# GpSimd instead of VectorE subtracts the parts of the gated state, and the wait on the output moves to the other state's transpose

## The chip, the cores and the metric

The kernel runs on one core of a Trainium2 chip. The time is the device time of one launch in microseconds (us). In the rows below and in the text times are microseconds unless ns is written. The engines are TensorE (PE for matrix products, PEld for the weight loads that go with them), VectorE (DVE), ScalarE (ACT), GpSimd (POOL) and SyncE (SP), which issues the DMAs.

## The reference

Input x is 2 batches of 2048 steps of 512 features, with a condition of 512 features per batch. Four layers follow each other, each added to its input:

- L0, a plain recurrence: `h = tanh(h @ Wh + x_t @ Wx + b)`;
- L1, a softmax over the two batches of the product of condition and input, which scales the input;
- L2, `tanh(x @ W_ih.T + h_term)`;
- L3, a gated recurrence:

```
z = sigmoid([x_t, h] @ Wz + bz);  r = sigmoid([x_t, h] @ Wr + br)
h_cand = tanh([x_t, r * h] @ Wh + bh)
h_new = (1 - z) * h + z * h_cand         # the output of the step
h_next = tanh(h_new @ Wp + bp) every 4th step, else h_new
```

All is fp32. The two recurrences are serial over 2048 steps, with only two rows (the batches) each.

## The kernel before, in words

The 2048 steps are cut into 128 chunks of 16 steps. Iteration i of every engine's program runs L0 on chunk i, L1 and L2 on chunk i - 1 and L3 on chunk i - 2, so that a step of the gated recurrence (state h) and one of the plain recurrence (state l) run side by side. The first three and the last four iterations are written out, the others are a hardware loop. In the last two iterations only the gated recurrence is left.

A step is a fixed order of pieces on each engine; between engines semaphores set the order, within an engine the program's order does. On TensorE a step (`step`, L548) is four pieces: `ps_r` (h times the reset weights), `ps_z` (h times the update weights), `ps_c` (r * h times the candidate weights) and `ps_l` (l times its weights). A product is small in rows and so it is put down as 32 x 4 rows; VectorE transposes it back (L694 for the halves of ps_r and ps_c, L690 for ps_l, ps_z and others). ps_r and ps_c are computed in two halves of columns, n = 0 and n = 1, each with its own semaphore; the inputs come in two halves too (`halved_product`), and half 0 of the inputs is used for three of the eight sub-products before the second half is waited for.

`ps_z` and `ps_l` are computed in bf16 from three parts of the state: the top 16 bits of the fp32 word, the top 16 bits of the rest, and those of the rest of that. So the state has to be subtracted twice: part 1 = part 0 - top(part 0), part 2 = part 1 - top(part 1). For l this is GpSimd's work (`split`, L379 and L383), for h VectorE's (`split_state`, L753 and L757). `h_parts_ready` then lets TensorE begin ps_z.

The chain of a step is: ps_r, transposes (L694), `r_tanh` (L902), `rh` (L778), ps_c, transposes (L694), tanh (L920), and the scan (L822) that forms the new state from the tanh, from `scan_mul` (L917) and from the kept part `scan_add` (L814). The last two depend on ps_z by its transpose (L690), `z_pre` (L740) and `z_tanh` (L914). State h lies in `h_even` or `h_odd` in turn; every fourth step writes `h_pre`, which goes through a propagation product ps_p and a tanh (L931) into `h_odd`. The words of a state are 3 apart, since the scan writes three words for each element; the parts lie in the words between.

GpSimd also adds each new state to the input (`output`, L372, tile y, semaphore `y_ready`). The scan of a step overwrites the state of two steps before, so VectorE must not run it before the output of that step has been read: VectorE waits for `y_ready` once in every step, ahead of the transpose of the first half of ps_r, which waits for its product as well. GpSimd has in addition L1's and L2's elementwise work in steps 0 to 2, 4, 5, 8 and 9 of a chunk (qx, qx_half, qx_sum, shifted, denom, weight, x2, mid_pre, x3_new).

After every second step TensorE's program branches back (`pair_of_steps`), and after every fourth it runs the propagation product and one product of the middle layers.

Of the kernel before, what the change touches and what calls it, by code (L numbers as in the profile page):

```python
# [39 lines left out]
STEPS = QUAD // B  # L40
ROWS = STEPS * B
CHUNKS = T // STEPS
PROP = 4
LAG = 2
# [9 lines left out]
def cond_resid_kernel(nc, xT, condT, w_rnn_x, w_rnn_h, b_rnn, w_ih, w_hh, b_ih, b_hh,  # L54
# [5 lines left out]
    with ctx:  # L60
# [288 lines left out]
        def _(pool):  # L349
# [16 lines left out]
            def output(i, u):  # L366
# [4 lines left out]
                rows = slice(B * u, B * (u + 1))  # L371
                tt(y[:, :, rows], x3[:, :, rows], part(h, 0), ALU.add).then_inc(y_ready, 1)  # L372

            def split(i, u):


                t = STEPS * i + u
                pool.wait_ge(l_state_done, t + 1)
                tt(l_state[:, :, 1, :], l_state[:, :, 0, :], top_halves(l_state[:, :, 0, :]), ALU.subtract).then_inc(l_rest_done, 1)  # L379
                pool.wait_ge(l_rest_done, t + 1)  # L380
                if rnn_runs(i, u + 1):
                    pool.wait_ge(l_seeded, t + 2)
                tt(l_state[:, :, 2, :], l_state[:, :, 1, :], top_halves(l_state[:, :, 1, :]), ALU.subtract).then_inc(l_ready, 1)  # L383
# [4 lines left out]
            def iteration(i):  # L388
# [2 lines left out]

                    after(pool, stored, 16 * (i - LAG))
                for u in range(STEPS):
                    if gru and u > 0:
                        output(i, u - 1)
                    if mid and u == 5:
                        pool.wait_ge(expd_done, i)
                        tt(denom[:, :], by_step(expd[:, :])[:, :, 0], by_step(expd[:, :])[:, :, 1], ALU.add).then_inc(denom_done, 1)
# [274 lines left out]
        def _(dve):  # L673
# [15 lines left out]
            def transposed(tile, psum):  # L689
                return nc.vector.transpose(tile, psum[:, 0:P])  # L690
# [40 lines left out]
            rnn_input_rows(1)  # L731
            dve.wait_ge(states_set, 1)

            def rnn_T(i, u):

                dve.wait_ge(l_product, STEPS * i + u + 1)
                transposed(flat(l_T[:, :, :]), ps_l).then_inc(l_T_done, 1)

            def summed_parts(tile, rows):
# [4 lines left out]
                dve.wait_ge(l_T_done, STEPS * i + u + 1)  # L744
                summed_parts(l_pre, l_T[:, :, 0:PARTS * B].rearrange("p k (q b) -> p k b q", b=B)).then_inc(l_pre_done, 1)

            def split_state(i, u):


                t = STEPS * (i - LAG) + u  # L750
                h = entering(u)
                dve.wait_ge(state_ready[1], t + AHEAD)
                tt(part(h, 1), part(h, 0), part_top(h, 0), ALU.subtract).then_inc(h_rest_done, 1)  # L753
                if rnn_behind(i, u):
                    rnn_T(i, u - 1)
                dve.wait_ge(h_rest_done, t + 1)
                tt(part(h, 2), part(h, 1), part_top(h, 1), ALU.subtract).then_inc(h_parts_ready, 1)  # L757

            def iteration(i):
                rnn, mid, gru, proj = running(i)  # L760
                for u in range(STEPS):
                    t = STEPS * (i - LAG) + u
                    if gru:
                        split_state(i, u)

                    if rnn_behind(i, u) and not gru:
                        rnn_T(i, u - 1)
                        rnn_pre(i, u - 1)
                    if gru:

                        after(dve, y_ready, t - 1)
                        transpose_piece(0, r_product, ps_r, R_AT, r_T, r_T_done, t + 1)
                        if rnn_behind(i, u):
                            rnn_pre(i, u - 1)
                        transpose_piece(1, r_product, ps_r, R_AT, r_T, r_T_done, t + 1)
                        for n, k in enumerate(PIECES):
                            dve.wait_ge(r_tanh_done[n], t + 1)
                            nc.vector.scalar_tensor_tensor(rh[:, k, :], r_tanh[:, k, :], 1.0, part(entering(u), 0, k), ALU.add, ALU.mult).then_inc(rh_ready[n], 1)  # L778

                        dve.wait_ge(z_product, t + 1)  # L780
                        transposed(flat(z_T[:, :, :]), ps_z).then_inc(z_T_done, 1)
                        dve.wait_ge(z_T_done, t + 1)
                        summed_parts(z_pre, z_T[:, :, 0:PARTS * B].rearrange("p k (b q) -> p k b q", b=B)).then_inc(z_pre_done, 1)
# [203 lines left out]
```

## Time and profile before

| | |
|---|---|
| median of 3 runs | 8024.46 us (8020.84 to 8026.06) |
| the profiled execution | 8022.06 us, span 8020.0 us |
| TensorE | products 7833.1 us busy (98%), weight loads 7272.5 us (91%) |
| VectorE | 5797.7 us (72%), 32189 instructions |
| ScalarE | 4387.8 us (55%) |
| GpSimd | 1875.3 us (23%), 8458 instructions |
| DMA | 13 GB/s over the span |

TensorE's clock is granted in full in all but the first slices of the span. The busy time of products is modelled and overlaps short waits, so a product engine at 98% may still stand waiting between pieces; the starts of the weight loads in the timeline show that.

### The profile page before, as it was taken

To read this page: it belongs to the slowest core of one execution; us is meant where nothing else is said; L and a number is where in the kernel's file an instruction comes from. 1 tells how busy PE (TensorE), PEld (TensorE's weight loads), DVE (VectorE), ACT (ScalarE), POOL (GpSimd) and SP (SyncE) were. 2 spreads that over 40 slices of the span, in tenths; PEclk is the share of its full clock that TensorE was granted. 3 is DMA by queue.
4 is the path that set the end of the run, shared out by engine and by line. 5 is a ranking of instruction groups with operands and counts; after the bars stand their busy time and mean duration, and the time that the engine had idled before them with its cause. 6 is when DMAs were issued, how large, how long until landed. Compare 5 with 4: busy or idle time off the path is not lost.

```text
span 8020.0 us, 1075499 instructions
## 1 busy us (share of the span) xinstructions
PE 7833.1 (98%) x488504; PEld 7272.5 (91%) x488504; DVE 5797.7 (72%) x32189; ACT 4387.8 (55%) x26367; POOL 1875.3 (23%) x8458
## 2 busy tenths in 40 slices
PE   6999999999999999999999999999999999999998
PEld 5999999999999999999999999999999999999987
DVE  4777777777777777777777777777777777777766
ACT  2555555555555555555555555555555555555554
POOL 2222222222222222222222222222222222222221
PEclk7999999999999999999999999999999999999999
DMA  2000000000000000000000000000000000000000
GB/s 72 11 11 13 12 11 11 13 12 11 11 14 11 11 11 14 11 11 11 14 11 11 12 13 11 11 12 13 11 11 12 13 11 11 13 12 11 11 11 9
DMA packets 151746, 105.04 MB, mean 13 GB/s; under 512 B 17025, under 2 KB 150529, under 8 KB 150529
## 3 DMA queue, kind: packets, MB, share of 16 engines
q1 hardware_dynamic: 151680, 104.21, 4.2%
q8 instruction: 36, 0.59, 0.0%
q14 instruction: 30, 0.24, 0.0%
HBM read 62.20 MB, written 41.94 MB: 13 GB/s over the span
## 4 chain that ended last, share of the span: by engine, by line
PE 97%; DVE 1%; issue 1%; ACT 0%; POOL 0%; DMA 0%; SPq 0%; POOLq 0%; DVEq 0%
PE ps_r L487 25%; PE ps_c L487 24%; PE ps_l L476 18%; PE ps_z L476 17%; PE ps_mid L454 7%; PE ps_p L465 6%; DVE p_T L690 1%; ACT h_odd L931 0%; DVE ps_c L694 0%; DVE l_T L690 0%; POOL l_state L379 0%; POOL l_state L383 0%; DMA rnn_h<-w_rnn_h 0%; ACT l_state L873 0%; DVE l_pre L740 0%
## 5 line engine op out<-in xcount | busy, mean ns | idle before, releaser
L487 PE MATMUL ps_c<-c_h,rh 128*2 128x64 f32 x131072 | 2235.1, 219 | 14.3 <-issue 12.1
L487 PEld LDWEIGHTS ps_c<-c_h,rh 128*2 128x2 f32 x131072 | 1843.2, 84 | 116.0 <-issue 14.1
L902 ACT ACTIVATE r_tanh<-ps_r 128x4 f32<-128x4 f32 x4096 | 709.6, 173 | 2221.9 <-DVE ps_r L694 2216.4
L476 PE MATMUL ps_l<-rnn_h_parts,l_state 128*6 128x128 bf16 x98304 | 1798.6, 220 | 51.5 <-POOL l_state L383 47.0
L694 DVE STREAM_TRANSPOSE ps_r<-ps_r 128x64 f32<-128x64 f32 x4096 | 1079.3, 265 | 701.5 <-PE ps_r L487 635.3
L476 PEld LDWEIGHTS ps_l<-rnn_h_parts,l_state 128*6 128x6 bf16 x98304 | 1518.6, 86 | 70.8 <-ACT ps_l L841 51.1
L487 PE MATMUL ps_r<-r_h,h_odd 128*2 128x64 f32 x65536 | 1125.1, 219 | 87.2 <-ACT h_odd L931 82.4
L379 POOL TENSOR_TENSOR l_state<-l_state 128x8 f32<-128x8 f32 x2048 | 412.9, 202 | 3261.7 <-ACT l_state L873 3261.7
L694 DVE STREAM_TRANSPOSE ps_c<-ps_c 128x64 f32<-128x64 f32 x4096 | 1052.8, 262 | 161.6 <-PE ps_c L487 40.4
L487 PE MATMUL ps_r<-r_h,h_even 128*2 128x64 f32 x65536 | 1152.0, 219 | 13.4 <-DVE h_even L822 8.0
L487 PEld LDWEIGHTS ps_r<-r_h,h_odd 128*2 128x2 f32 x65536 | 942.7, 85 | 243.0 <-ACT h_odd L931 98.3
L487 PEld LDWEIGHTS ps_r<-r_h,h_even 128*2 128x2 f32 x65536 | 944.8, 84 | 88.3 <-DVE h_even L822 30.4
L920 ACT ACTIVATE scan_add<-ps_c 128x4 f32<-128x4 f32 x4096 | 719.9, 176 | 312.3 <-DVE ps_c L694 223.7
L476 PE MATMUL ps_z<-z_h_parts,h_even 128*6 128x128 bf16 x49152 | 883.2, 219 | 1.1 <-issue 1.1
L476 PE MATMUL ps_z<-z_h_parts,h_odd 128*6 128x128 bf16 x49152 | 878.7, 219 | 1.0 <-issue 1.0
L476 PEld LDWEIGHTS ps_z<-z_h_parts,h_even 128*6 128x6 bf16 x49152 | 745.6, 86 | 1.3 <-issue 1.3
L476 PEld LDWEIGHTS ps_z<-z_h_parts,h_odd 128*6 128x6 bf16 x49152 | 742.3, 86 | 1.2 <-issue 1.2
L690 DVE STREAM_TRANSPOSE l_T<-ps_l 128x128 f32<-128x128 f32 x2048 | 648.7, 317 | 71.2 <-PE ps_l L476 63.1
L690 DVE STREAM_TRANSPOSE z_T<-ps_z 128x128 f32<-128x128 f32 x2048 | 648.7, 317 | 32.6 <-PE ps_z L476 30.5
L841 ACT ACTIVATE ps_z<-gates_seeds 128x128 f32<-128x128 f32 x2048 | 575.7, 281 | 151.8 <-DVE z_T L690 31.0
L844 ACT ACTIVATE ps_r<-gates_seeds 128x128 f32<-128x128 f32 x2048 | 556.4, 272 | 16.8 <-DMA gates_seeds<-gates_spill 12.1
L931 ACT ACTIVATE h_odd<-p_T 128x4 f32<-128x4 f32 x1022 | 154.8, 199 | 749.0 <-DVE p_T L690 749.0
(101 smaller groups left out, 10046.5 us busy)
## 6 DMA issues: line engine op xcount, KB each, us to landing
gates_spill<-gates_rows SPq DMA_DIRECT2D x128, 192.0 KB, 1.9
gates_seeds<-gates_spill SPq DMA_DIRECT2D x512, 32.0 KB
x_next<-xT SPq DMA_DIRECT2D x128, 64.0 KB, 1.8
x_mid<-xT SPq DMA_DIRECT2D x128, 64.0 KB, 1.8
rnn_spill<-rnn_rows SPq DMA_DIRECT2D x128, 64.0 KB, 1.6
rnn_seeds<-rnn_spill SPq DMA_DIRECT2D x512, 16.0 KB
gates_seeds<-gates_spill SPq DMA_DIRECT2D x512, 16.0 KB
y_out<-y SPq DMA_DIRECT2D x128, 64.0 KB, 1.6
```

The lines of the kernel that those rows point to most:

```text
L379: tt(l_state[:, :, 1, :], l_state[:, :, 0, :], top_halves(l_state[:, :, 0, :]), ALU.subtract).then_inc(l_rest_done, 1)
L454: last = nc.tensor.matmul(psum[QUAD * j:QUAD * j + rows, 0:width], stationary(k), weights(k, j), start=(k == 0), stop=(k == KT - 1))
L465: last = nc.tensor.matmul(psum[QUAD * j:QUAD * j + B, 0:P], stationary(k), w[:, k, P * j:P * (j + 1)], start=False, stop=(k == KT - 1), sk ...
L476: last = nc.tensor.matmul(psum[QUAD * j:QUAD * j + PARTS * B, 0:P], state_parts(k), w_parts[:, k, j, q, :], start=False, stop=(k == KT - 1 ...
L487: last = nc.tensor.matmul(pair[QUAD * j:QUAD * j + B, n, at:at + W], stationary(k), w[:, k, P * j + W * n:P * j + W * (n + 1)], start=Fals ...
L690: return nc.vector.transpose(tile, psum[:, 0:P])
L694: nc.vector.transpose(pieces[n].rearrange("p k r -> p (k r)"), pair[:, n, at:at + W]).then_inc(T_done[n], 1)
L841: return nc.scalar.activation(psum[:, 0:P], rows, ACT.Copy)
L844: return nc.scalar.activation(pair[:, :, at:at + W], rows.rearrange("p (h n) -> p h n", h=2), ACT.Copy)
L902: nc.scalar.activation(r_tanh[:, k, :], r_T[n][:, :, 0:B], ACT.Tanh, scale=0.5).then_inc(r_tanh_done[n], 1)
L920: nc.scalar.activation(scan_add[:, k, :, 0], c_T[n][:, :, 0:B], ACT.Tanh).then_inc((c_and_kept_done, c_tanh_high_done)[n], 1)
L931: nc.scalar.activation(part(h_odd, 0, k), p_T[:, k, 0:B], ACT.Tanh).then_inc(state_ready[n], 1)
```

## The change

VectorE's `split_state` goes to GpSimd. There it stands ahead of the output of the step before, except in the first step of a propagation group, in which the output stays first. The wait on `y_ready` goes from the transpose of ps_r to the transpose of ps_l, or stays where no ps_l is transposed in the step. The arithmetic is the same.

```diff
@@ GpSimd @@
+            def split_state(i, u):
+                t = STEPS * (i - LAG) + u
+                h = entering(u)
+                pool.wait_ge(state_ready[1], t + AHEAD)
+                tt(part(h, 1), part(h, 0), part_top(h, 0), ALU.subtract).then_inc(h_rest_done, 1)
+                pool.wait_ge(h_rest_done, t + 1)
+                tt(part(h, 2), part(h, 1), part_top(h, 1), ALU.subtract).then_inc(h_parts_ready, 1)
...
                 for u in range(STEPS):
-                    if gru and u > 0:
-                        output(i, u - 1)
+                    if gru:
+                        if u > 0 and u % PROP == 0:
+                            output(i, u - 1)
+                        split_state(i, u)
+                        if u % PROP:
+                            output(i, u - 1)
@@ VectorE @@
-            def rnn_T(i, u):
+            def rnn_T(i, u, gru=False):
                 dve.wait_ge(l_product, STEPS * i + u + 1)
+                if gru:
+                    after(dve, y_ready, STEPS * (i - LAG) + u)
                 transposed(flat(l_T[:, :, :]), ps_l).then_inc(l_T_done, 1)
...
-            def split_state(i, u):
-                t = STEPS * (i - LAG) + u
-                h = entering(u)
-                dve.wait_ge(state_ready[1], t + AHEAD)
-                tt(part(h, 1), part(h, 0), part_top(h, 0), ALU.subtract).then_inc(h_rest_done, 1)
-                if rnn_behind(i, u):
-                    rnn_T(i, u - 1)
-                dve.wait_ge(h_rest_done, t + 1)
-                tt(part(h, 2), part(h, 1), part_top(h, 1), ALU.subtract).then_inc(h_parts_ready, 1)
...
-                    if gru:
-                        split_state(i, u)
-
-                    if rnn_behind(i, u) and not gru:
-                        rnn_T(i, u - 1)
-                        rnn_pre(i, u - 1)
-                    if gru:
-
-                        after(dve, y_ready, t - 1)
+                    if rnn_behind(i, u):
+                        rnn_T(i, u - 1, gru)
+                        if not gru:
+                            rnn_pre(i, u - 1)
+                    elif gru:
+                        after(dve, y_ready, t - 1)
+                    if gru:
                         transpose_piece(0, r_product, ps_r, R_AT, r_T, r_T_done, t + 1)
```

## Rows read from the trace of the kernel before

**Rows 1.** The page's part on the chain that ended last, shares by engine.

```profile
PE 97%; DVE 1%; issue 1%; ACT 0%; POOL 0%; DMA 0%; SPq 0%; POOLq 0%; DVEq 0%
```

**Rows 2.** Groups by line: shapes, count; busy us, mean ns; idle before, releaser.

```profile
L379 POOL TENSOR_TENSOR l_state<-l_state 128x8 f32<-128x8 f32 x2048 | 412.9, 202 | 3261.7 <-ACT l_state L873 3261.7
```

**Rows 3.** Timeline, position 1: start, length, engine, line, operation, tiles, count, [idle].

```profile
4006.84 0.40 DVE L822 TENSOR_TENSOR_SCAN h_even<-scan_mul,scan_add 128x12 f32<-128x12 f32 x2
...
4007.08 0.89 PEld L487 LDWEIGHTS ps_r<-r_h,h_even 128*2 128x2 f32 x64
...
4007.31 0.21 POOL L372 TENSOR_TENSOR y<-x,h_even 128x8 f32<-128x8 f32 x1 [0.95 <-DVE h_even L822]
...
4007.92 0.72 PEld L476 LDWEIGHTS ps_z<-z_h_parts,h_even 128*6 128x6 bf16 x48
4007.96 0.27 DVE L694 STREAM_TRANSPOSE ps_r<-ps_r 128x64 f32<-128x64 f32 x1 [0.21 <-PE ps_r L487]
...
4008.13 0.15 DVE L740 TENSOR_REDUCE l_pre<-l_T 128x8 f32<-128x24 f32 x1
4008.22 0.27 DVE L694 STREAM_TRANSPOSE ps_r<-ps_r 128x64 f32<-128x64 f32 x1
...
4008.46 0.43 DVE L778 SCALAR_TENSOR_TENSOR rh<-r_tanh,h_even 128x4 f32<-128x4 f32 x2
...
4008.68 0.89 PEld L487 LDWEIGHTS ps_c<-c_h,rh 128*2 128x2 f32 x64
...
4009.49 0.27 DVE L694 STREAM_TRANSPOSE ps_c<-ps_c 128x64 f32<-128x64 f32 x1
4009.52 0.72 PEld L476 LDWEIGHTS ps_l<-rnn_h_parts,l_state 128*6 128x6 bf16 x48
...
4010.00 0.18 DVE L822 TENSOR_TENSOR_SCAN h_odd<-scan_mul,scan_add 128x12 f32<-128x12 f32 x1
...
4010.35 0.89 PEld L487 LDWEIGHTS ps_r<-r_h,h_odd 128*2 128x2 f32 x64
```

**Rows 4.** Timeline, end of position 2 and start of position 3.

```profile
4012.47 0.32 POOL L413 TENSOR_TENSOR qx_half<-qx 128x64 f32<-128x64 f32 x1
...
4012.76 0.27 DVE L694 STREAM_TRANSPOSE ps_c<-ps_c 128x64 f32<-128x64 f32 x1
...
4012.87 0.25 POOL L416 TENSOR_TENSOR qx_sum<-qx_half 128x32 f32<-128x32 f32 x1
4012.94 0.21 ACT L917 ACTIVATE scan_mul<-z_tanh 128x8 f32<-128x8 f32 x1
...
4013.06 0.18 ACT L920 ACTIVATE scan_add<-ps_c 128x4 f32<-128x4 f32 x1
...
4013.27 0.52 DVE L822 TENSOR_TENSOR_SCAN h_even<-scan_mul,scan_add 128x12 f32<-128x12 f32 x2
...
4013.51 0.90 PEld L487 LDWEIGHTS ps_r<-r_h,h_even 128*2 128x2 f32 x64
...
4014.36 0.72 PEld L476 LDWEIGHTS ps_z<-z_h_parts,h_even 128*6 128x6 bf16 x48
```

**Rows 5.** Timeline, position 7: the candidate's first transpose, scan_mul and the tanh.

```profile
4030.70 0.27 DVE L694 STREAM_TRANSPOSE ps_c<-ps_c 128x64 f32<-128x64 f32 x1
...
4030.93 0.21 ACT L917 ACTIVATE scan_mul<-z_tanh 128x8 f32<-128x8 f32 x1
...
4031.04 0.47 ACT L920 ACTIVATE scan_add<-ps_c 128x4 f32<-128x4 f32 x2
```

**Rows 6.** Timeline, start of position 6.

```profile
4025.48 0.21 POOL L372 TENSOR_TENSOR y<-x,h_odd 128x8 f32<-128x8 f32 x1
...
4025.96 0.72 PEld L476 LDWEIGHTS ps_z<-z_h_parts,h_odd 128*6 128x6 bf16 x48
```

**Rows 7.** Timeline of GpSimd, then of VectorE, end of position 8.

```profile
4036.26 0.43 POOL L432 TENSOR_TENSOR mid_pre<-mid_T,h_term 128x32 f32<-128x32 f32 x2
...
4036.49 0.25 DVE L822 TENSOR_TENSOR_SCAN h_even<-scan_mul,scan_add 128x12 f32<-128x12 f32 x1
```

## The prediction

> **What bounds the kernel now.** I read the chain that ended last first: it is TensorE for 97% of the span [rows 1]. That alone is no verdict, because a TensorE that waits a few hundredths at each hand-over still looks busy. So I then read the timeline of one chunk, chunk after chunk being alike. A chunk has 16 steps; I call them positions 0 to 15. A step has four TensorE pieces: ps_r, ps_z, ps_c, ps_l. The times are read in position 1 to 3 of the chunk at 4003. In position 1 the weight loads of the four begin at 4007.08, 4007.92, 4008.68 and 4009.52, and the next ps_r at 4010.35 [rows 3]. A ps_r or ps_c piece takes 0.84 to the next piece where nothing holds that one (4007.08 to .92, 4008.68 to 4009.52); ps_z, and ps_l which has as many loads, about 0.65 (the row of 0.72 less the time of its last load), which makes 2.98 of 3.27. The rest is waiting, at three kinds of place.
>
> (a) ps_c waits for rh. TensorE could follow ps_z at about 4008.57 and ps_c starts at 4008.68, which is 0.05 after the first of the two rh is through (4008.46 plus 0.17; the row's 0.43 spans two). Its way there is: transpose of the first half of ps_r at 4007.96, r_tanh, rh at 4008.46.
>
> (b) After an even position, ps_r waits for the first scan: in position 2 the scans start at 4013.27, one lasts 0.18, and ps_r follows 0.06 later at 4013.51 [rows 4], 3.16 after its last start.
>
> (c) After positions 1, 5, 9 and 13 TensorE branches back; ps_r comes 0.83 after ps_l (4009.52 to 4010.35), of which ps_l takes 0.65. There TensorE itself is what is late: the first scan was over at 4010.18, 0.17 before ps_r [rows 3].
>
> **The part that removes a wait.** The transpose of the first half of ps_r carries two waits, r_product and y_ready. It starts 0.88 after its piece's first load (4007.08 to 4007.96). The transpose of the first half of ps_c has one wait, the same shape, the same number and order of matmuls before it, and starts 0.81 after (4008.68 to 4009.49) [rows 3]. y_ready was satisfied long before, so I put the 0.07 down to handling a second wait. The change moves y_ready to the l_T transpose. That one has VectorE idle behind it (0.21 before the ps_r transpose, in that row's brackets), and can pay 0.07 for nothing; what it signals is consumed by l_pre, which comes after the ps_r transpose anyway.
>
> Follow the 0.07. The ps_r transpose goes to 4007.89; rh to 4008.39. The second ps_r transpose (4008.22) does not move: it starts 1.14 after ps_r's first load, as late as its product allows, so VectorE is free again at about 4008.39 (a 64-column transpose lets the next instruction start 0.17 later: 4007.96 to 4008.13). ps_c starts at 4008.61 or .62; ps_z's loads are out by 4008.57, so TensorE can take it. Gain at ps_c 0.065. The second rh doesn't move, ps_c now catches up with it and loses about 0.01: ps_l gains 0.05.
>
> What is late next decides by position. *Positions 1 and 13* (TensorE late, place c): the next ps_r moves by the whole 0.05; the scan, 0.17 early, doesn't object. *Positions 2, 10, 14* (place b): the scan needs two things, the tanh of ps_c and the kept part from z. The transpose at 4012.76 (0.27) is through at 4013.03 and the tanh starts 4013.06; but ScalarE's scan_mul, which depends on z, starts at 4012.94, and the tanh cannot follow sooner than 0.11 behind it. That 0.11 is shown in position 7, where the transpose was through at 4030.97 and the tanh still starts only at 4031.04, behind scan_mul at 4030.93 [rows 5]. So the z chain is level with the c chain to 0.01, z's own start does not move, and these positions gain 0.004, in round numbers nothing. *Positions 0, 4, 8, 12*: VectorE has an extra piece of work between z_pre and the ps_c transpose, which hangs on z; nothing gained. This is the important finding: the removed 0.07 is worth its price only in positions whose end is TensorE's.
>
> **The part that moves the subtractions.** VectorE loses two instructions a step, at a time when it idles afterwards; worth nothing. GpSimd gets two, and ps_z waits for them. GpSimd starts its y output 0.07 after the second scan (scans end 4007.24, y 4007.31 [rows 3]). Take that as the start of the first subtraction. Length 0.205 each, from the same shape on the same engine, 202 ns with packed parts [rows 2]; between two dependent GpSimd instructions 0.08 (4012.47 plus 0.32 to 4012.87) [rows 4]; from a semaphore to TensorE 0.05 (rh to ps_c). Together: y's old start + 0.205 + 0.08 + 0.205 + 0.055 = +0.545. Position 1: 4007.86 against ps_z at 4007.92: covered with 0.06. Position 3: the scans end 4013.79, so y's place is 4013.86, and 4013.86 + 0.545 = 4014.405 against 4014.36 [rows 4]: 0.045 late. But the ps_c of the position before was earlier by 0.05, and its second scan with it, where VectorE is free for it: after positions 10 and 14 the lateness is 0.00. In position 2 GpSimd's qx_sum lies beside VectorE's work, so there I count half of the 0.05: position 3 starts z about 0.03 late, and by the z chain its propagation too: +0.03. Position 11: 0. Position 7: its scan comes early enough, ps_r is no longer held up: -0.01. The two output adds move behind the subtractions and are needed a step later only; of the group's first position the output stays ahead, with over 1 us of room.
>
> *Positions 5 and 6*: the second scan of position 5 is held up by the 128x128 multiplication on GpSimd and ends near 4025.40; y 4025.48, ps_z 4025.96 [rows 6]. With the sum above ps_z comes at 4026.025, +0.06, and no earlier ps_c helps since the scan's end is GpSimd's. What position 5 gains is lost in the wait. Both together +0.06. *Position 9*: the second scan of position 8 lasts 0.25 (4036.49) because GpSimd's fourth mid_pre began before it (two of them fill 4036.26 to 4036.69) and holds it [rows 7]; 0.05 earlier it starts ahead of that one and takes 0.18. Then ps_r isn't held up any more and ps_c comes 0.11, ps_l 0.10 sooner: -0.10. In *position 15* TensorE's instructions come in fits; the removed wait is worth between 0 and 0.07, I take 0.02.
>
> The Trainium skill bears on that hold-up: *GPSIMD Engine Reference*, section 1, Specifications, says GpSimd shares its SBUF interfaces with VectorE, with contention for VectorE instructions with two SBUF inputs. The trace agrees: 0.25 against 0.18 for the scan [rows 7]. By this rule the change itself adds no hold-up, since subtractions and output lie beside transposes and a reduction.
>
> **Sum** for a chunk: positions 1 and 13 -0.10; 9 -0.10; 2, 10, 14 -0.01; 3 +0.03; 5 and 6 +0.06; 7 -0.01; 15 -0.02; the others 0: -0.15. 126 chunks run both recurrences: -19 us. In the last 31 steps l is over, the double wait stays, and the subtractions cost about 0.05 in some 23 of them: +1. So -18 from the profiled execution's 8022.1 (span 8020.0): 8004. The median of the runs shown is 2.4 above that execution: 8006.
>
> **Bounds of what the trace doesn't show.** The subtraction on GpSimd with stride 3 and a 2-byte operand: from 0.20 [rows 2] to 0.25 (qx_sum, 128x32, four times the data [rows 4]). At 0.25 the +0.545 is 0.09 larger: positions 3, 6, 11 +0.09 each, 2, 7, 9, 14 +0.05 each (their cover is 0.03 to 0.04), 10 +0.02: 0.49 x 126 = +62 against the -18, or 8068. I take 0.205, since shape and number of elements are those of the 202 ns row. The second wait: between 0 (both are looked at together) and 0.07. The second scans: if each came 0.05 earlier with no hold-up, positions 3 and 6 cost nothing, and with 0.07 in position 15 the sum is -0.29 x 126 = -37.
>
> **Rivals.** (A) The forecast: half of the gain is blocked by z. (B) *z does not bind, every step gains its 0.05 to 0.07*: 16 x 0.06 x 126 = -121, 7904. For it: the waits on ps_c in every step. Against it: tanh 0.11 behind scan_mul in position 7 and 0.12 in position 2. Partly true it is the bound above, -37, near 7987. (C) *Slower: the z product waits for GpSimd.* One mechanism: each nanosecond by which a subtraction is longer counts twice in ps_z's start in positions 3, 6, 11, and in more positions once 0.03 to 0.06 of cover is used up. Break-even is near 23 ns per subtraction (0.23 each). I price it at 0.235, 0.06 more in z: 3 x 0.06 and 4 x 0.02 make 0.26 x 126 = +33, so 8024 - 18 + 33 = 8039. For it: nothing in the trace has this operand pattern. Against: y, which reads the state with the same stride of 3, takes 0.21 [rows 3]. The Trainium skill (*GPSIMD Engine Reference*, section 4.1, Engine selection) advises against two-input elementwise work on GpSimd, about 2x slower; as an estimate from that page this would take the time above 8068. The trace doesn't agree for so small a tile: 202 ns, against the 0.18 of one VectorE scan row. (D) *The change doesn't do what it says: the second wait costs nothing*, and the 0.07 is something else in how ps_r is made ready. Then only costs are left: positions 3, 7, 11 +0.05 each, 6 +0.06: +0.21 x 126 + 1 = +28, 8052. Against it: two pieces alike but for the wait. The Trainium skill says in *VectorE: DVE Perf Modes*, section Rules for kernel authors, to minimize the count of instructions "not sems"; by that rule this rival would be the case. The 0.07 between 0.88 and 0.81 speaks against the rule here.
>
> **How the numbers follow.** What a measurement of this kernel can tell from no change is about 0.2%, 16 us: faster means below 8008. A has 0.55, B in its partial form 0.15 (in its full form 0.02), C 0.18, D 0.10. A's own range is 7992 to 8020, so a little over half of it (0.30) is faster and the rest the same. Faster: 0.30 + 0.17 = 0.47; slower (above 8040): most of D, half of C, 0.17; same 0.36. The range takes in partial B and C: 7976 to 8050.
>
> **What would show it.** Right: the first ps_r transpose 0.81 behind ps_r's load; two GpSimd subtractions of 0.20 that start 0.07 behind the second scan; ps_c 1.54 after ps_r where it was 1.60; step lengths 0.05 down in positions 1 and 13, 0.10 in 9, unchanged in 2, 10, 14, the pair 5 and 6 up by 0.06, position 3 up by 0.03. Wrong: 0.88 still there (D), subtractions of 0.23 or more (C), even positions shorter by 0.04 (B), or a VectorE instruction that lengthens beside the moved ones.

## The result and the profile after

| | before | after |
|---|---|---|
| median of 6 runs each | 8024.8 us (8020.84 to 8028.45) | 7990.16 us (7987.43 to 7993.47) |
| the profiled execution | 8022.06 us, span 8020.0 | 7989.61 us, span 7987.6 |
| granted clock, mean of the span | 0.995 | 0.994 |

The ratio is 0.9957 with a 95% interval of 0.9944 to 0.997: 34.6 us or 0.43% faster. The forecast was 8006, within 7976 to 8050; the result lies inside, 16 us under the forecast, and on its "faster" side.

The first line of the page on busy time, of after:

```profile
PE 7801.6 (98%) x488504; PEld 7284.0 (91%) x488504; DVE 5405.1 (68%) x28093; ACT 4425.1 (55%) x26367; POOL 2660.4 (33%) x12554
```

VectorE has lost 4096 instructions and GpSimd has gained as many. The chain of waits after reads as [rows 1] does, TensorE 97%. It cannot tell what changed. No transpose got longer beside the moved work: one of 128 columns takes 0.317 and one of 64 columns 0.265, before and after.

The groups of the moved subtractions, after (line, operation, shapes, count; busy us, mean ns; idle time before and what ended it). They answer to [rows 2]:

```profile
L380 POOL TENSOR_TENSOR h_odd<-h_odd 128x8 f32<-128x8 f32 x1024 | 212.6, 208 | 1067.0 <-ACT h_odd L934 505.7 <-DVE h_odd L825 371.2 <-DMA y_out<-y 175.3
L380 POOL TENSOR_TENSOR h_even<-h_even 128x8 f32<-128x8 f32 x1024 | 212.3, 207 | 1017.6 <-DVE h_even L825 1006.7
L382 POOL TENSOR_TENSOR h_odd<-h_odd 128x8 f32<-128x8 f32 x1024 | 211.2, 206 | 80.1
```

Two things are to be seen here: 207 ns, as costed; and in the first row the last releaser, a DMA. On h_odd, 175 us of the subtraction's idle time end with the store of y. No step of the prediction has it.

Position 1, timeline of after, which answers to [rows 3] (start, length, engine, line, operation, tiles, count, [idle before]):

```profile
3809.78 0.39 DVE L825 TENSOR_TENSOR_SCAN h_even<-scan_mul,scan_add 128x12 f32<-128x12 f32 x2
...
3810.02 0.89 PEld L501 LDWEIGHTS ps_r<-r_h,h_even 128*2 128x2 f32 x64 [0.17 <-DVE h_even L825]
...
3810.26 0.21 POOL L380 TENSOR_TENSOR h_even<-h_even 128x8 f32<-128x8 f32 x1 [0.98 <-DVE h_even L825]
3810.54 0.20 POOL L382 TENSOR_TENSOR h_even<-h_even 128x8 f32<-128x8 f32 x1
3810.70 0.21 POOL L372 TENSOR_TENSOR y<-x,h_even 128x8 f32<-128x8 f32 x1
3810.83 0.27 DVE L708 STREAM_TRANSPOSE ps_r<-ps_r 128x64 f32<-128x64 f32 x1 [0.34 <-PE ps_r L501]
3810.86 0.72 PEld L490 LDWEIGHTS ps_z<-z_h_parts,h_even 128*6 128x6 bf16 x48
...
3811.55 0.92 PEld L501 LDWEIGHTS ps_c<-c_h,rh 128*2 128x2 f32 x64
...
3812.42 0.72 PEld L490 LDWEIGHTS ps_l<-rnn_h_parts,l_state 128*6 128x6 bf16 x48
```

ps_r to its first transpose is 0.81 (3810.02 to 3810.83), it was 0.88. ps_c comes 1.53 after ps_r, it was 1.60; ps_l 2.40, it was 2.44. ps_z comes 0.84 after ps_r as before: the subtractions are covered here.

I then measured each position in the trace's records: the time from ps_r's first load to the next one, as the mean of 122 chunks, in us. Those are the chunks from the third on that lie in the hardware loop.

| position | before | after | change | predicted |
|---|---|---|---|---|
| 1, 13 | 3.276, 3.274 | 3.231, 3.234 | -0.044, -0.041 | -0.05 each |
| 9 | 3.334 | 3.287 | -0.047 | -0.10 |
| 2, 10, 14 | 3.157, 3.157, 3.158 | 3.138, 3.138, 3.144 | -0.019, -0.019, -0.014 | -0.01 in all |
| 3 | 4.909 | 4.872 | -0.037 | +0.03 |
| 5 and 6 | 6.583 | 6.580 | -0.003 | +0.06 |
| 7 | 4.947 | 4.921 | -0.025 | -0.01 |
| 11 | 6.309 | 6.271 | -0.038 | 0 |
| 15 | 5.933 | 5.897 | -0.036 | -0.02 |
| 0 | 3.412 | 3.494 | +0.081 | 0 |
| 4, 8, 12 | 3.281, 3.179, 3.642 | 3.283, 3.178, 3.643 | +0.002, -0.002, +0.001 | 0 |
| chunk | 61.552 | 61.311 | -0.241 | -0.15 |

-0.241 a chunk is -30 us in 126 chunks. The two traces differ by 32.4. Of that, -4.6 lie in a single chunk, the first one behind the hardware loop: it takes 70.6 before and 66.0 after, and 66.0 to 69.7 in the traces of the experiments. No run says why it varies, so this part isn't put down to the change.

The one position that lost, position 0, timeline of after:

```profile
3805.37 0.35 SPq L343 DMA_DIRECT2D y_out<-y  x1
...
3806.29 0.30 ACT L934 ACTIVATE h_odd<-p_T 128x4 f32<-128x4 f32 x2 [1.62 <-DVE p_T L704]
...
3806.59 1.00 PEld L501 LDWEIGHTS ps_r<-r_h,h_odd 128*2 128x2 f32 x64
...
3807.09 0.21 POOL L380 TENSOR_TENSOR h_odd<-h_odd 128x8 f32<-128x8 f32 x1 [1.38 <-DMA y_out<-y]
...
3807.63 0.66 PEld L490 LDWEIGHTS ps_z<-z_h_parts,h_odd 128*6 128x6 bf16 x48
```

The state is there at 3806.59 at the latest, when ps_r begins; the subtraction starts 0.50 after that, released by a DMA. The head of a chunk on GpSimd has a wait on `stored`, so that y is not overwritten before its store is through. It stood ahead of an output that had time; now the subtraction stands behind it, and ps_z behind that.

Position 3, end of the position before it and its start, timeline of after, which answers to [rows 4]:

```profile
3815.84 0.21 ACT L920 ACTIVATE scan_mul<-z_tanh 128x8 f32<-128x8 f32 x1
...
3815.96 0.48 ACT L923 ACTIVATE scan_add<-ps_c 128x4 f32<-128x4 f32 x2
...
3816.15 0.50 DVE L825 TENSOR_TENSOR_SCAN h_even<-scan_mul,scan_add 128x12 f32<-128x12 f32 x2
...
3816.39 0.89 PEld L501 LDWEIGHTS ps_r<-r_h,h_even 128*2 128x2 f32 x64
...
3817.27 0.67 PEld L490 LDWEIGHTS ps_z<-z_h_parts,h_even 128*6 128x6 bf16 x48
...
3818.18 0.32 DVE L704 STREAM_TRANSPOSE z_T<-ps_z 128x128 f32<-128x128 f32 x1
```

ps_z comes 0.88 after ps_r where it was 0.85 [rows 4], late as forecast. But z's transpose comes 1.79 after ps_r, as early as before (medians 1.799 before, 1.791 after). The lateness has gone between the two. And the scan starts 0.19 behind the tanh (3815.96 to 3816.15), where it was 0.21 [rows 4].

### The profile page after: what moved, and what is told of

Read it like the earlier page. It is cut to its first block, busy times and chain, and to the rows that moved or that the text cites. A ratio compares the mean times of both kernels' runs of the same rounds, so it can differ in the third digit from the quotient of the medians.

```text
span 7987.6 us, 1075868 instructions
## 1 busy us (share of the span) xinstructions
PE 7801.6 (98%) x488504; PEld 7284.0 (91%) x488504; DVE 5405.1 (68%) x28093; ACT 4425.1 (55%) x26367; POOL 2660.4 (33%) x12554
## 4 chain that ended last, share of the span: by engine, by line
PE 97%; DVE 1%; issue 1%; ACT 0%; POOL 0%; DMA 0%; SPq 0%; POOLq 0%; DVEq 0%
PE ps_r L501 26%; PE ps_c L501 23%; PE ps_l L490 18%; PE ps_z L490 17%; PE ps_mid L468 7%; PE ps_p L479 6%; DVE p_T L704 1%; ACT h_odd L934 0%; DVE ps_c L708 0%; DVE l_T L704 0%; DMA rnn_h<-w_rnn_h 0%; POOL l_state L389 0%; POOL l_state L393 0%; ACT l_state L876 0%; DVE l_pre L756 0%
## 5 line engine op out<-in xcount | busy, mean ns | idle before, releaser
L501 PEld LDWEIGHTS ps_c<-c_h,rh 128*2 128x2 f32 x131072 | 1908.3, 84 | 27.2 <-issue 11.7
L389 POOL TENSOR_TENSOR l_state<-l_state 128x8 f32<-128x8 f32 x2048 | 415.3, 203 | 1534.8 <-ACT l_state L876 1534.7
L923 ACT ACTIVATE scan_add<-ps_c 128x4 f32<-128x4 f32 x4096 | 699.4, 171 | 284.4 <-DVE ps_c L708 76.0
L490 PEld LDWEIGHTS ps_z<-z_h_parts,h_odd 128*6 128x6 bf16 x49152 | 722.6, 86 | 15.0 <-POOL h_odd L382 8.0
L490 PEld LDWEIGHTS ps_z<-z_h_parts,h_even 128*6 128x6 bf16 x49152 | 720.7, 86 | 3.4 <-issue 1.6
L704 DVE STREAM_TRANSPOSE l_T<-ps_l 128x128 f32<-128x128 f32 x2048 | 627.6, 306 | 138.7 <-PE ps_l L490 101.2
L393 POOL TENSOR_TENSOR l_state<-l_state 128x8 f32<-128x8 f32 x2048 | 416.2, 203 | 553.7 <-ACT ps_l L844 542.1
```

Source lines behind the costliest of these rows:

```text
L490: last = nc.tensor.matmul(psum[QUAD * j:QUAD * j + PARTS * B, 0:P], state_parts(k), w_parts[:, k, j, q, :], start=False, stop=(k == KT - 1 ...
L501: last = nc.tensor.matmul(pair[QUAD * j:QUAD * j + B, n, at:at + W], stationary(k), w[:, k, P * j + W * n:P * j + W * (n + 1)], start=Fals ...
L923: nc.scalar.activation(scan_add[:, k, :, 0], c_T[n][:, :, 0:B], ACT.Tanh).then_inc((c_and_kept_done, c_tanh_high_done)[n], 1)
```

## The experiments

Four theories were at stake beside the rivals of the prediction; the expectations name others where they use them. *N, second wait*: handling any second wait costs the 0.07, as the prediction had it. *O, order*: the 0.07 is paid only where the wait that comes last in time is also written last, directly ahead of the instruction, as r_product is before the change. *S, store*: position 0's loss is the wait on `stored`. *Z*: even positions gain only what ScalarE's scan_mul leaves. Each ratio stands against the kernel before, run beside the experiment.

**e1, the wait on the store later.**

```diff
-                if gru:
-                    after(pool, stored, 16 * (i - LAG))
...
                         split_state(i, u)
+                        if u == 0:
+                            after(pool, stored, 16 * (i - LAG))
```

> The changed kernel with one line moved: GpSimd's wait on the store of the last chunk's y goes from the head of the chunk to behind the first step's subtractions. Theory S (in position 0 GpSimd stands at that wait when the state is ready, and ps_z waits for it): the first subtraction of position 0 starts 0.07 behind its state as in all others, ps_z of position 0 comes 0.84 to 0.95 after ps_r instead of 1.07, position 0 is shorter by about 0.08, and the time falls by 126 x 0.08 = 10 us, to about 7980. Rival F (the late start there is the branch back and the fetch of instructions on GpSimd): nothing moves, 7990.

Measured 7978.95 us (7977.43 to 7981.85), ratio 0.9943 [0.9929, 0.9956]. Position 0 takes 3.406, as before the change (3.412). The timeline of e1 there:

```profile
3798.93 1.02 PEld L500 LDWEIGHTS ps_r<-r_h,h_odd 128*2 128x2 f32 x64
3799.02 0.20 POOL L380 TENSOR_TENSOR h_odd<-h_odd 128x8 f32<-128x8 f32 x1 [0.80 <-ACT h_odd L933]
```

S holds: the subtraction starts 0.09 behind ps_r's load, not 0.50, and its releaser is the state's activation. One moved line avoids this loss of 11 us.

**e2, only the wait moved**: the kernel before, VectorE subtracts, and y_ready is waited for at the transpose of ps_l.

```diff
                 if rnn_behind(i, u):
-                    rnn_T(i, u - 1)
+                    rnn_T(i, u - 1, True)     # waits for y_ready there
...
-                        after(dve, y_ready, t - 1)
+                        if not rnn_behind(i, u):
+                            after(dve, y_ready, t - 1)
```

> The kernel before, with only the wait on y_ready moved to the transpose of ps_l; VectorE still subtracts the parts. Theory W (the whole gain is the wait; the subtractions on GpSimd only cost or are covered): the first transpose of ps_r starts 0.81 after ps_r's loads instead of 0.88, positions 1 and 13 are 0.05 shorter, 2, 10 and 14 0.02 to 0.03, and the time is that of the changed kernel without its late subtraction in position 0 and with 0.06 less in position 6: 7965 to 7980. Rival V (part of the gain is VectorE's freed time): 8000 to 8015.

Measured 7981.08 us (7979.54 to 7984.46), 0.9945 [0.9932, 0.9959]. That is 1 us above the range expected under theory W and far from rival V's. The move of the wait alone brings more than the whole change. Position 6 was expected to be 0.06 shorter; it stays as long as in after (3.340 against 3.339), since the transpose of ps_l with both its waits stands between VectorE's two subtractions there.

**e3, only the subtractions moved**: the kernel after, y_ready waited for at the transpose of ps_r again.

```diff
-                if gru:
-                    after(dve, y_ready, STEPS * (i - LAG) + u)
...
+                        after(dve, y_ready, t - 1)
                         transpose_piece(0, r_product, ps_r, R_AT, r_T, r_T_done, t + 1)
```

> The changed kernel, but the wait on y_ready stays at the first transpose of ps_r as before; GpSimd subtracts the parts. Theory W: no gain is left, ps_c starts 1.60 after ps_r again, and the costs of the move stand alone: position 0 +0.08, position 6 +0.02 to 0.06, positions 3, 7 and 11 0 to +0.05: 8024 + 126 x (0.10 to 0.25), 8037 to 8055. Rival V: a part of the gain stays, below 8020.

Measured 7990.89 us (7990.12 to 7996.19), 0.9959 [0.9945, 0.9972]: the expectation was wrong. Both waits are written where they were before the change, and the transpose still comes at 0.81. The time alone would fit rival V, that VectorE's freed time brings the gain; e2 rules that out, and e8 will, since VectorE still subtracts in both. The timeline of e3, position 2:

```profile
3811.45 0.89 PEld L501 LDWEIGHTS ps_r<-r_h,h_odd 128*2 128x2 f32 x64
...
3812.27 0.27 DVE L708 STREAM_TRANSPOSE ps_r<-ps_r 128x64 f32<-128x64 f32 x1 [0.37 <-PE ps_r L501]
```

The records of single waits, event by event, tell why, and the timeline doesn't have them. Before, the transpose carried the wait on y_ready, and r_product stood in an event instruction of its own ahead of it: semaphore at 0.787 after ps_r's load, event instruction at 0.814, transpose at 0.881. In e3 the wait on y_ready rides on a register instruction that stands ahead of the transpose, issued during the transpose of ps_l, and the transpose carries r_product alone: 24 ns from semaphore to start. So what costs is not that there are two waits, but which of them is handled apart. That made theory O.

**e4, a second wait where there was none**: the kernel after with y_ready at the first transpose of ps_c.

```diff
+                        after(dve, y_ready, t - 1)
                         transpose_piece(0, c_product, ps_c, C_AT, c_T, c_T_done, t + 1)
```

> The changed kernel with one more wait, on the y_ready count that is satisfied long before, at the first transpose of ps_c. If a second wait on a VectorE instruction costs 0.07 by itself: this transpose starts 0.88 (plus about 0.02 of its product's own delay) after ps_c's loads instead of 0.84, i.e. 0.05 to 0.07 later than in the changed kernel; the tanh of ps_c and the scan then follow about 0.05 later, and even positions are 0.02 to 0.04 longer (c binds again by 0.03): 7990 + 2016 steps x 0.02, near 8025. If the 0.07 was something else than the wait: same transposes, 7990.

Measured 8030.67 us (8029.09 to 8035.49), 1.0007 [0.9998, 1.0016], 40 us above after. The timeline of e4, position 2:

```profile
3830.57 0.92 PEld L501 LDWEIGHTS ps_c<-c_h,rh 128*2 128x2 f32 x64
...
3831.48 0.27 DVE L708 STREAM_TRANSPOSE ps_c<-ps_c 128x64 f32<-128x64 f32 x1
```

0.91 from ps_c's load to its transpose. In medians the transpose goes from 2.374 to 2.445 after ps_r (+0.071), and steps 2, 3, 6, 10, 11 and 14 are 0.045 to 0.051 longer than in after. The satisfied wait costs the same 0.071 on another transpose.

**e8, the two waits swapped**: the kernel before, and nothing but the order of the waits.

```diff
-                        after(dve, y_ready, t - 1)
-                        transpose_piece(0, r_product, ...)
+                        dve.wait_ge(r_product[0], t + 1)
+                        after(dve, y_ready, t - 1)
+                        nc.vector.transpose(r_T[0]..., ps_r[:, 0, R_AT:R_AT + W]).then_inc(r_T_done[0], 1)
```

> The kernel before, in which only the order of the two waits at the first transpose of ps_r is swapped in the program: first r_product, then y_ready. VectorE still subtracts, nothing is moved. Theory O (the 0.07 comes from which of the two waits gets an instruction of its own: before, it is the late one, r_product; swapped, it is y_ready, long satisfied, and the transpose itself carries r_product): the transpose starts 0.81 after ps_r's loads, and the time is that of the wait moved alone, 7981, or a little less, since l_T keeps one wait and ps_z of position 6 comes 0.05 earlier: 7970 to 7983. Rival N (two waits on one instruction cost 0.07 in any order): 8025.

Measured 7977.41 us (7975.06 to 7979.64), 0.994 [0.9926, 0.9953]: 47 us from the order of two lines, 13 more than from the change. The timeline of e8, position 1, VectorE still subtracting:

```profile
3802.21 0.89 PEld L487 LDWEIGHTS ps_r<-r_h,h_even 128*2 128x2 f32 x64
...
3802.41 0.17 DVE L753 TENSOR_TENSOR h_even<-h_even 128x8 f32<-128x8 f32 x1
...
3803.02 0.27 DVE L773 STREAM_TRANSPOSE ps_r<-ps_r 128x64 f32<-128x64 f32 x1
...
3803.74 0.92 PEld L487 LDWEIGHTS ps_c<-c_h,rh 128*2 128x2 f32 x64
```

0.81 and 1.53, the two times of after, with both waits ahead of the transpose. O holds, N doesn't. In its records r_product is now on the transpose and y_ready in the event instruction. Position 0 alone keeps a late transpose (1.02 after ps_r's load, 0.93 in after): there a register instruction stands between the two waits, r_product rides on it at 0.94, and so the late wait is the one apart again.

**e10, e4 with the order turned round**: c_product first, then y_ready.

```diff
+                        dve.wait_ge(c_product[0], t + 1)
+                        after(dve, y_ready, t - 1)
+                        nc.vector.transpose(c_T[0]..., ps_c[:, 0, C_AT:C_AT + W]).then_inc(c_T_done[0], 1)
```

> The changed kernel with the additional, long satisfied wait at the first transpose of ps_c, as in the run with a second wait there (8031), but with c_product first in the program and y_ready second. Theory O: y_ready gets the instruction of its own and runs while VectorE waits anyway, the transpose starts 0.84 after ps_c's loads as in the changed kernel, time 7988 to 7994. Theory N (any second wait costs): 8031.

Measured 7991.59 us (7990.98 to 7994.06), 0.9962 [0.9949, 0.9975], the time of after. The timeline of e10, position 3:

```profile
3830.02 0.92 PEld L501 LDWEIGHTS ps_c<-c_h,rh 128*2 128x2 f32 x64
...
3830.86 0.27 DVE L816 STREAM_TRANSPOSE ps_c<-ps_c 128x64 f32<-128x64 f32 x1
```

0.84, against 0.91 in e4. The same pair of waits costs 39 to 40 us in one order and nothing in the other.

**e7, the output first**: e1 with y ahead of the subtractions from the third step of a chunk on.

```diff
-                        if u > 0 and u % PROP == 0:
+                        if u > 1:
                             output(i, u - 1)
                         split_state(i, u)
```

> The kernel with GpSimd's subtractions and the later wait for the store (7979), in which from the third step of a chunk on the output stands ahead of the subtractions. They start about 0.25 later in 10 of 16 steps. If a late ps_z costs what it is late less 0.045 that TensorE's matmuls make up: in positions 2, 10 and 14 ps_z's loads begin near 1.06 after ps_r instead of 0.84, z's transpose at 1.96 instead of 1.79, and the step is 0.15 to 0.18 longer; positions 3, 7, 11 0.2 longer, 5, 9, 13 0.1 to 0.2: in all 1.5 to 2.0 a chunk, time 8170 to 8230. If z had room to spare: below 8050.

Measured 8118.99 us (8117.2 to 8122.55), 1.0117 [1.0102, 1.0133]: the direction as expected, the size too high. The timeline of e7, position 2:

```profile
3871.85 0.89 PEld L500 LDWEIGHTS ps_r<-r_h,h_odd 128*2 128x2 f32 x64
...
3872.10 0.21 POOL L372 TENSOR_TENSOR y<-x,h_odd 128x8 f32<-128x8 f32 x1 [0.52 <-DVE h_odd L824]
3872.26 0.21 POOL L380 TENSOR_TENSOR h_odd<-h_odd 128x8 f32<-128x8 f32 x1
...
3872.81 0.66 PEld L489 LDWEIGHTS ps_z<-z_h_parts,h_odd 128*6 128x6 bf16 x48
...
3873.70 0.32 DVE L703 STREAM_TRANSPOSE z_T<-ps_z 128x128 f32<-128x128 f32 x1
```

The output puts the subtraction off by 0.16 (3872.10 to .26), not by the 0.25 that was expected (a dependent pair takes 0.28 from start to start, 3810.26 to .54 in after), for the two do not depend on each other. And it gives the size of what position 3 showed: in position 2 ps_z is 0.12 later than in e1 and z's transpose only 0.07. In positions 3 and 11 ps_z comes at 1.052, 0.21 later than where nothing holds it (0.840), and z's transpose 0.16 later than there. So of what ps_z is late, the first 0.05 cost nothing.

**e6, scan_mul on GpSimd**: e1, and ScalarE no longer has scan_mul ahead of the tanh.

```diff
+                        tt(scan_mul[:, :, :, 1], ones..., z_tanh[:, :, :], ALU.subtract).then_inc(c_and_kept_done, 1)   # GpSimd
...
-                        nc.scalar.activation(scan_mul[:, :, :, 1], z_tanh[:, :, :], ACT.Copy, bias=1.0, scale=-1.0)
```

> The same kernel (7979), with 1 - z_tanh subtracted by GpSimd instead of copied by ScalarE, so that ScalarE is free for the tanh of ps_c. To be read in positions 10 and 14, where GpSimd has nothing else. If scan_mul on ScalarE is what holds the tanh (theory Z): the tanh starts 2.67 after ps_r instead of 2.71 and lasts 0.177 instead of 0.158, the scan starts near 2.88 instead of 2.90, steps 0.02 shorter. If something else holds it: tanh at 2.71. In positions 1, 4, 5, 8 and 9 GpSimd's other work waits behind it and is later; the time as a whole may rise, 7975 to 8030.

Measured 8022.67 us (8015.98 to 8024.88), 0.9996 [0.9987, 1.0005]. The timeline of e6, position 10, whose ps_r starts at 3854.16:

```profile
3856.80 0.21 POOL L417 TENSOR_TENSOR scan_mul<-ones,z_tanh 128x8 f32<-128x8 f32 x1 [0.47 <-ACT z_tanh L920]
3856.83 0.18 ACT L924 ACTIVATE scan_add<-ps_c 128x4 f32<-128x4 f32 x1
...
3857.04 0.18 DVE L828 TENSOR_TENSOR_SCAN h_even<-scan_mul,scan_add 128x12 f32<-128x12 f32 x1
```

The tanh comes at 2.67 instead of 2.71 after ps_r and the step is 0.02 shorter (3.119 against 3.137). So scan_mul is what holds the tanh up, Z holds there. In position 14 tanh and scan come earlier by as much (the scan 2.883, from 2.901), but the step isn't shorter (3.149 against 3.146): something else ends it, which wasn't followed. Positions 0, 2, 6 and 9 are 0.06 to 0.11 longer than in e1, and with them the whole loses 44 us. In 2 and 6 GpSimd's own subtraction starts 0.11 and 0.08 later after ps_r. In the queue the work of the other layers now stands behind the third instruction, as expected; which of it does the harm wasn't followed. The tanh lasts 0.178 here, and 0.158 in e1 and after: that is the size of the even positions' unforeseen gain, below.

**e5, the 128x128 multiplication later**: e1, and x2 goes from step 5 behind step 6's output.

```diff
+                    if mid and u == 6:
+                        pool.wait_ge(weight1_done, i)
+                        tt(x2[:, :, :], x1[:, :, :], weight1..., ALU.mult).then_inc(x2_done, 1)
...
-                        pool.wait_ge(weight1_done, i)     # in step 5
-                        tt(x2[:, :, :], x1[:, :, :], weight1..., ALU.mult).then_inc(x2_done, 1)
```

> The same kernel (7979), and the 128x128 multiplication x2 goes from position 5 into position 6, behind the output. Theory H (it holds VectorE's second scan of position 5, 0.47 instead of 0.18): the scan ends 0.27 earlier, ps_r of position 6 isn't held up, ps_z comes 0.84 after it instead of 1.09, position 6 takes 3.15 instead of 3.34, and VectorE's rh of position 6 (start 1.32) may be held to 1.45 without being late. Time 7979 - 126 x 0.18 = 7956. Rival: the hold-up goes to another VectorE instruction and nothing or half is gained, 7968 to 7985.

Measured 7955.72 us (7954.15 to 7958.06), 0.9914 [0.99, 0.9927]. Positions 5 and 6, timeline of e5:

```profile
3807.12 0.51 DVE L825 TENSOR_TENSOR_SCAN h_odd<-scan_mul,scan_add 128x12 f32<-128x12 f32 x2
...
3807.44 0.89 PEld L501 LDWEIGHTS ps_r<-r_h,h_odd 128*2 128x2 f32 x64
...
3807.71 0.21 POOL L380 TENSOR_TENSOR h_odd<-h_odd 128x8 f32<-128x8 f32 x1 [0.37 <-DVE h_odd L825]
...
3808.28 0.72 PEld L490 LDWEIGHTS ps_z<-z_h_parts,h_odd 128*6 128x6 bf16 x48
```

ps_z comes at 0.84, after 1.095; position 6 takes 3.138 instead of 3.339. The pair of scans takes 0.51 where it took 0.80 with the multiplication beside it, as this row of after shows:

```profile
3827.46 0.80 DVE L825 TENSOR_TENSOR_SCAN h_odd<-scan_mul,scan_add 128x12 f32<-128x12 f32 x2
```

**e9, e8 with x2 in step 6 and mid_pre as one addition** (VectorE subtracts).

```diff
-                        for k in range(KT):
-                            last = tt(by_step(mid_pre[:, k, :]), by_step(mid_T[:, k, :]),
-                                      h_term[:, k, :].unsqueeze(1).to_broadcast([P, STEPS, B]), ALU.add)
-                        last.then_inc(mid_pre_done, 1)
+                        tt(mid_pre..., mid_T..., h_term.unsqueeze(2).to_broadcast([P, KT, STEPS, B]), ALU.add).then_inc(mid_pre_done, 1)
```

> The kernel before with the two waits swapped (7977), the multiplication x2 moved from position 5 into position 6 behind the output, and mid_pre of position 8 written as one 128x128 addition instead of four of 128x32. Theory H (a VectorE instruction with two SBUF inputs is held until the GpSimd instruction that was under way is through): position 6 3.14 instead of 3.32, the second scan of position 8 ends 0.11 earlier and position 9 is 0.06 shorter (3.24 instead of 3.30); first scan of position 8 held by up to 0.01. 7977 - 126 x (0.19 + 0.06) = 7946. Rival: only x2 counts, position 9 stays 3.30: 7954.

Measured 7958.02 us (7955.77 to 7962.87), 0.992 [0.9906, 0.9933], 12 above the expectation. Position 9 is right (3.242, from 3.334 before), position 6 isn't (3.218 instead of 3.14). The timeline of e9, position 6:

```profile
3810.31 0.89 PEld L486 LDWEIGHTS ps_r<-r_h,h_odd 128*2 128x2 f32 x64
...
3810.74 0.46 POOL L398 TENSOR_TENSOR x<-x,weight 128x128 f32<-128x128 f32 x1
3810.87 0.36 DVE L756 TENSOR_TENSOR h_odd<-h_odd 128x8 f32<-128x8 f32 x1
```

VectorE's subtraction takes 0.36 instead of 0.13 beside the multiplication and ends just after it. Position 6 is 0.08 longer than expected by it, 10 of the 12 us. With the subtractions on GpSimd itself that can't be: there they stand in one queue with x2, ahead of it. In these runs it is the one thing for which moving them paid.

**e11, the best of both**: e5 with mid_pre as one addition.

> The changed kernel with the wait for the store behind the first subtractions, x2 in position 6 behind the output (7956 so far), and mid_pre as one addition. GpSimd does the subtractions itself, so x2, behind them in its queue, cannot hold them up, as it held VectorE's second subtraction of position 6 in the run before. Theory H: position 6 3.14, position 9 3.24 instead of 3.29, time 7956 - 126 x 0.055 = 7949. Rival: the single addition holds the first scan of position 8 and the gain in 9 is lost there, 7956.

Measured 7945.81 us (7944.01 to 7949.48), 0.9903 [0.9886, 0.9919], faster than both kernels (44 us below after). The timeline of e11, end of position 8:

```profile
3816.46 0.41 POOL L445 TENSOR_TENSOR mid_pre<-mid_T,h_term 128x128 f32<-128x128 f32 x1 [0.46 <-DVE mid_T L702]
...
3816.77 0.47 DVE L823 TENSOR_TENSOR_SCAN h_even<-scan_mul,scan_add 128x12 f32<-128x12 f32 x2
```

One addition takes 0.41 where four took 0.84, and position 9 takes 3.244 instead of 3.290 in e5.

## Why the prediction was right, and where not

*The removed wait: right in size, right in place, half right in cause.* 0.07 at the transpose, 0.07 at ps_c, 0.04 at ps_l, and -0.044 and -0.041 in positions 1 and 13 were forecast as 0.07, 0.065, 0.05, -0.05. Rival D (no effect of the wait) is out by e8, e10 and after. But "handling a second wait" was too wide: e8 has both waits and no cost. It is the order.

*The z chain as the next limit: the mechanism right, its size off.* The prediction let positions 2, 10 and 14 gain 0.01 in all; they gained 0.052. scan_mul starts at the same time as before and the tanh 0.11 to 0.12 behind it. But a tanh whose input has been waiting takes 0.158, not 0.177, and the scan comes 0.02 earlier (2.902 instead of 2.922). The mis-sized term is the tanh's own length. It is worth 0.02 in each of these positions. It isn't what shortened position 7, where the tanh took 0.158 before too: there the second scan, which the propagation product waits for, comes 0.033 earlier after ps_r (3.231 instead of 3.264). Rival B in its full form (7904) is refuted: no even position gained 0.06, and none the 0.04 that the prediction named as B's sign. B's partial form gave 7987, 3 us from the result, but not by what happened: it had the second scans free everywhere and 0.07 in position 15, and nothing gained in position 3. The nearness is luck.

*Late ps_z: right at the load, wrong at its end.* Position 3 was forecast to start ps_z 0.03 late and does so by 0.036. The +0.03 that should follow did not: z's transpose is not late at all, since the first product starts 0.054 behind the first load where that comes in time (0.840 and 0.894 after ps_r) and 0.009 behind the late one (0.885 and 0.894). About 0.05 of lateness is taken up there (e7). In place of +0.03 and 0, positions 3 and 11 gained 0.037 and 0.038. The same 0.05 is in position 6: ps_z is 0.11 later, z's transpose 0.058, the step 0.041, and with position 5's gain of 0.044 the pair is even, where +0.06 was forecast. These, with the term above, are most of what the forecast was too high by.

*Position 9: half on average, the whole in a quarter of the chunks.* -0.047 instead of -0.10. The scan did come earlier, but only just ahead of GpSimd's fourth addition. The timeline of after, end of position 8, which answers to [rows 7]:

```profile
3838.68 0.84 POOL L446 TENSOR_TENSOR mid_pre<-mid_T,h_term 128x32 f32<-128x32 f32 x4 [0.46 <-DVE mid_T L704]
...
3838.99 0.57 DVE L825 TENSOR_TENSOR_SCAN h_even<-scan_mul,scan_add 128x12 f32<-128x12 f32 x2
```

Two scans take 0.57, still held up to about the additions' end at 3839.52; unheld, a pair takes 0.47 (e11). In another chunk of the same trace:

```profile
1999.32 0.87 POOL L446 TENSOR_TENSOR mid_pre<-mid_T,h_term 128x32 f32<-128x32 f32 x4 [0.46 <-DVE mid_T L704]
...
1999.63 0.47 DVE L825 TENSOR_TENSOR_SCAN h_even<-scan_mul,scan_add 128x12 f32<-128x12 f32 x2
```

Here the scans take 0.47, and the additions 0.87 instead of 0.84: the addition was the one held. Over the 122 chunks the second scan is held in 89 and free in 33. Position 9 takes 3.304 behind a held one and 3.239 behind a free one, and 3.239 is the forecast -0.10. So the step that failed is that coming earlier would be enough: the scan comes 0.04 earlier after ps_r. Before, it starts 0.028 behind the recorded start of the fourth addition and is held in every chunk; after, it starts 0.008 to 0.018 ahead of it, and that is on the edge. With one addition no scan was held and the missing 0.05 came (e11). The share of free ones differs from run to run (none in e1, 26 of 122 in e5), so up to 2 us of the differences between runs can be this.

*Position 0: a step that the prediction lacked.* It named what stands behind each new wait on GpSimd, but not what waits already stood ahead of the place where the subtractions went. 0.081 a chunk, 10 us.

*Rival C*, each subtraction 0.23 or more: refuted, 0.207.

The Trainium skill (*GPSIMD Engine Reference*, section 4.1, Engine selection) with its factor of about two stays without support here: 207 ns on GpSimd stand against 130 to 174 on VectorE (0.17 in e8's row), 1.2 to 1.6 times.

*In sum* the forecast had -18 and the kernel -34.6. By terms, a chunk: positions 3 and 11 gave 0.105 more than forecast, 5 and 6 0.06, 2, 10 and 14 0.04, 7 and 15 0.03 together; position 0 took 0.08, and 9, 1 and 13 0.07. That is 0.09 more a chunk, 11 us; some 4 us more are those of the one chunk behind the loop. The result lies 2 us under the range of A itself (7992 to 8020) and within the stated range, with 0.24 a chunk too little gain on one side and 0.15 too little loss on the other. That they partly cancel is luck; the removed wait itself was right.

What stays open: what splits position 15's gain (its TensorE instructions come in fits); what decides between scan and addition in position 8, where held and free scans overlap in how far ahead they start (0.008 to 0.016 and 0.013 to 0.018); and why the chunk behind the loop varies. None was tried alone.

## What to carry to other kernels

Where an instruction waits for two semaphores, look at how much later than its last semaphore it starts, against a twin with one wait: if the gap is about 0.1 instead of 0.02, write the wait that comes last in time first and the early one last, before moving any work. Before work moves to another engine's queue, list every wait that already stands there ahead of its new place, for the cover that such a wait had is gone with the first urgent instruction behind it. A short lateness at a weight load is not yet one at the product's end; follow it to the first reader of the product before it goes into a sum.

## What the runs showed of the hardware

- Two waits ahead of one VectorE instruction are not alike. The one written last is put into an instruction of its own ahead (or, where a register instruction stands there, one of the two rides on it: y_ready in e3, r_product in position 0 of e8). If the one apart is the late one, the transpose starts 0.095 after the semaphore (before), otherwise 0.024 (after, e3, e8). Over the run the difference is 39 us (e4 against e10) to 47 us (e8). The Trainium skill says in *VectorE: DVE Perf Modes*, section Rules for kernel authors, to minimize the count of instructions "not sems". The runs agree that a satisfied second wait can be free (e8, e10), and differ where it takes the place on the instruction from the late one (e4, +40 us).
- An activation of 128x4 takes 0.158 when it follows another without a gap and its input is there, 0.177 when it has waited for its input (before, after and e6, the candidate's tanh).
- Beside a 128x128 GpSimd operation a VectorE subtraction with two inputs is held and ends 0.03 behind that one: 0.36 instead of 0.13 (e9), while the transpose that began ahead of it keeps its 0.32. With one of 128x32 a scan takes 0.25 to 0.28 instead of 0.18 and ends 0.04 behind it; if the scan is just ahead, it keeps 0.18 and the GpSimd instruction takes 0.26 instead of 0.23 (33 of 122 chunks of after).
- Dependent GpSimd instructions are 80 ns apart, end to start (after); independent ones overlap by about 0.05 (0.16 from start to start at a length of 0.21, e7).
